# Output projection of a fused gated cross-attention block: first o tiles and a second quarter of wo loaded during the last attention batch

### What is the reference?

```python
# x (8, 112, 512), ctx (8, 375, 512); 16 query heads, 4 key/value heads of 128
q, k, v = layernorm(x) @ wq, layernorm(x) @ wk, layernorm(x) @ wv
k_ctx, v_ctx = ctx @ wk_ctx, ctx @ wv_ctx
q, k, k_ctx = rms_norm(q), rms_norm(k), rms_norm(k_ctx)    # q and k then get rotary positions
probs = softmax(q @ concat(k_ctx, k).T / sqrt(128) + causal_mask_on_self_keys)
o = probs @ concat(v_ctx, v)                               # (8, 112, 16 * 128)
x1 = x + tanh(g_xattn) * (o @ wo)                          # wo (2048, 512)
n = layernorm(x1)
w = top2(sigmoid(n @ gate_w.T) + router_bias)              # scores of the two, normalised
routed = sum_e w[e] * ((silu(n @ W1[e]) * (n @ W3[e])) @ W2[e])
shared = (silu(n @ sw1.T) * (n @ sw3.T)) @ sw2.T
out = x1 + tanh(g_ffn) * (routed + shared)
```

### Which lines change?

The buffers of attention that hold the context and its weights, those that later hold x_rows, raw expert weights and the hidden layer, and one buffer of the feed-forward layer are placed by hand in one region. When the last batch begins, the context parts are no longer read. Then the first two token tiles of o (their batches are stored long before) and the second quarter of wo are loaded into that region; the load of the first quarter moves ahead of the last batch as well. In the output projection the first quarter is split and multiplied in two halves of 2 heads; the load of tile 2's o waits for one split fewer than all, and the filler products at the stage's start are 8, not 14.

```diff
+W1, W2 = NH // NWO * DM, NH // NWO * DM + NH * 128
+WCTX = KT * 2 * KW * 4
+CTX_RAW, CTX_PART = -(-KT * T * 4 // 32) * 32, -(-KT * CR * 4 // 32) * 32
+EARLY = 2 * WCTX + CTX_RAW + 2 * NCT * CTX_PART
+FIRST_HEADS = ((0, 2), (2, 4), (4, 8), (8, 12), (12, 16))
...
+        early = -(-nc.sbuf_base // 32) * 32
+        const_sb("early_region", [128, EARLY // 4])
+
+        def placed(name, shape, offset, dt=F32):
+            assert offset + int(np.prod(shape[1:])) * 4 <= EARLY
+            return nc.alloc_sbuf_tensor_at(name, shape, dt, offset=early + offset)
+
+        raw0 = placed("expert_raw0", [128, EW], 0)
+        hidden = placed("shared_hidden", [128, NJ, NT], EW * 4)
+        wo = {"raw": const_sb("wo_raw0", [128, NH // NWO, DM]), "in": [ctx.enter_context(nc.semaphore(f"wo_in{i}")) for i in range(2)],
+              "next": raw0[:, 0:W1].rearrange("p (h d) -> p h d", h=NH // NWO), "o_in": ctx.enter_context(nc.semaphore("first_o_in")),
+              "o": [raw0[:, W1:W2], hidden[:].rearrange("p j n -> p (j n)")[:, 0:NH * 128]],
...
+            wch = placed("wctx_hi", [128, KT, 2, KW], 0, F32R)
+            wcl = placed("wctx_lo", [128, KT, 2, KW], WCTX, F32R)
+            tiles = {"raw": placed("ctx_raw", [128, KT, T], 2 * WCTX)}
+            tiles["parts"] = [[placed(f"ctx_t_{m}{i}", [128, KT, CR], 2 * WCTX + CTX_RAW + (2 * i + j) * CTX_PART, F32R) for j, m in enumerate(("hi", "lo"))]
...
+            "xg": [placed(f"x_rows{i}", [128, DM], XG + i * DM * 4) for i in range(4)],
...
-            up = {"raw": [dense_sb(f"up_raw{i}", [128, TB]) for i in range(RING)],
+            up = {"raw": [dense_sb(f"up_raw{i}", [128, TB]) for i in range(RING - 1)] + [placed("up_raw2", [128, TB], XG + 2 * DM * 4)],
...
+                def first_loads():
+
+                    HW = NH // NWO
+                    sp.dma_start(wo["raw"][:], io["wo"][:, 0:HW, :]).then_inc(wo["in"][0], 16)
+                    sp.wait_ge(vproj, B * NCT)
+                    for i in range(2):
+                        sp.wait_ge(o_out[i], 16 * 3 * (NKV // 2))
+                    for t in range(2):
+                        sp.dma_start(wo["o"][t].rearrange("p (h l) -> p h l", h=NH), scratch["o"][:, :, t * 128:(t + 1) * 128]).then_inc(wo["o_in"], 16)
+                    sp.dma_start(wo["next"], io["wo"][:, HW:2 * HW, :]).then_inc(wo["in"][1], 16)
...
                 for b in range(B):
+                    if is_last(b):
+                        first_loads()
                     batch(b, b % 2)
-                sp.dma_start(wo["raw"][:], io["wo"][:, 0:NH // NWO, :]).then_inc(wo["in"], 16)
...
                     if is_first(t, 4):
-                        sp.wait_ge(flo, 2 * NW)
+                        sp.wait_ge(flo, 2 * len(FIRST_HEADS) - 3 + t)
...
-                for n in range(NW):
-                    if n >= 2:
-                        sp.wait_ge(wlo, n - 1)
-                    if n:
-                        sp.dma_start(wraw[n % 2], io["wo"][:, n * HW:(n + 1) * HW, :]).then_inc(w_in[n % 2], 16)
-                    cols = slice(n * HW * 128, (n + 1) * HW * 128)
-                    for t in range(2):
-                        sp.dma_start(oraw[t][:, cols].rearrange("p (h l) -> p h l", h=HW), scratch["o"][:, n * HW:(n + 1) * HW, t * 128:(t + 1) * 128]).then_inc(first_in[n], 16)
+                for n in range(2, NW):
+                    sp.wait_ge(wlo, n)
+                    sp.dma_start(wraw[n % 2], io["wo"][:, n * HW:(n + 1) * HW, :]).then_inc(w_in[n % 2], 16)
...
-                for n in range(NW):
+                act.wait_ge(first_in, 32)
+                for first, last in FIRST_HEADS:
+                    n, own = first // HW, slice(first % HW, first % HW + last - first)
                     act.wait_ge(w_in[n % 2], 16 * (n // 2 + 1))
-                    nc.scalar.activation(woh[:, n * HW:(n + 1) * HW, :], wraw[n % 2], ACT.Copy).then_inc(whi, 1)
-                    cols = slice(n * HW * 128, (n + 1) * HW * 128)
-                    act.wait_ge(first_in[n], 32)
+                    nc.scalar.activation(woh[:, first:last, :], wraw[n % 2][:, own, :], ACT.Copy).then_inc(whi, 1)
+                    cols = slice(first * 128, last * 128)
                     for t in range(2):
                         nc.scalar.activation(oh[t][:, cols], oraw[t][:, cols], ACT.Copy).then_inc(fhi, 1)
...
-                for n in range(NW):
-                    dve.wait_ge(whi, n + 1)
-                    nc.vector.tensor_tensor(wol[:, n * HW:(n + 1) * HW, :], wraw[n % 2], f32(woh[:, n * HW:(n + 1) * HW, :]), ALU.subtract).then_inc(wlo, 1)
-                    cols = slice(n * HW * 128, (n + 1) * HW * 128)
+                for i, (first, last) in enumerate(FIRST_HEADS):
+                    n, own = first // HW, slice(first % HW, first % HW + last - first)
+                    if i == 2:
+                        for stored in wo["o_out"]:
+                            dve.wait_ge(stored, 16 * B * NKV // 2)
+                    dve.wait_ge(whi, i + 1)
+                    nc.vector.tensor_tensor(wol[:, first:last, :], wraw[n % 2][:, own, :], f32(woh[:, first:last, :]), ALU.subtract).then_inc(wlo, 1)
+                    cols = slice(first * 128, last * 128)
                     for t in range(2):
-                        dve.wait_ge(fhi, n * 2 + t + 1)
+                        dve.wait_ge(fhi, i * 2 + t + 1)
                         nc.vector.tensor_tensor(ol[t][:, cols], oraw[t][:, cols], f32(oh[t][:, cols]), ALU.subtract).then_inc(flo, 1)
...
-                keep_busy(nc, c, banks[7], 14)
-                for n in range(NW):
-                    pe.wait_ge(wlo, n + 1)
+                keep_busy(nc, c, banks[7], 8)
+                for i, (first, last) in enumerate(FIRST_HEADS):
+                    pe.wait_ge(wlo, i + 1)
                     for t in range(2):
-                        pe.wait_ge(flo, n * 2 + t + 1)
-                        heads(t, t, n * HW, (n + 1) * HW)
+                        pe.wait_ge(flo, i * 2 + t + 1)
+                        heads(t, t, first, last)
```

More of the change, by code:

```diff
@@ L145, in build @@
         }
-        wo = {"raw": const_sb("wo_raw0", [128, NH // NWO, DM]), "in": ctx.enter_context(nc.semaphore("wo_in0")),
+        early = -(-nc.sbuf_base // 32) * 32
[8 more added lines that the diff above has]
+              "o": [raw0[:, W1:W2], hidden[:].rearrange("p j n -> p (j n)")[:, 0:NH * 128]],
               "o_out": [ctx.enter_context(nc.semaphore(f"o_stored{i}")) for i in range(2)]}
         with ExitStack() as attn:
[L149 to L152, removed]
+            wch = placed("wctx_hi", [128, KT, 2, KW], 0, F32R)
+            wcl = placed("wctx_lo", [128, KT, 2, KW], WCTX, F32R)
+            tiles = {"raw": placed("ctx_raw", [128, KT, T], 2 * WCTX)}
+            tiles["parts"] = [[placed(f"ctx_t_{m}{i}", [128, KT, CR], 2 * WCTX + CTX_RAW + (2 * i + j) * CTX_PART, F32R) for j, m in enumerate(("hi", "lo"))]
                               for i in range(NCT)]
@@ L162, in build @@
         x1 = const_sb("x1", [128, NTT, DM])
-        hidden = const_sb("shared_hidden", [128, NJ, NT])
+        XG = EW * 4 + NJ * NT * 4
         routed = {
-            "raw0": const_sb("expert_raw0", [128, EW]),
-            "xg": [const_sb(f"x_rows{i}", [128, DM]) for i in range(2)],
+            "raw0": raw0,
+            "xg": [placed(f"x_rows{i}", [128, DM], XG + i * DM * 4) for i in range(4)],
             "x2_out": [ctx.enter_context(nc.semaphore(f"x2_stored{i}")) for i in range(2)],
@@ L1176, in out_projection @@
         woh, wol = sb("wo_hi", [128, NH, DM], F32R), sb("wo_lo", [128, NH, DM], F32R)
-        spare = routed["raw0"]
         later = hidden[:].rearrange("p j n -> p (j n)")
-        W1, W2 = HW * DM, HW * DM + NH * 128
         assert W2 <= EW
-        wraw = [wo["raw"][:], spare[:, 0:W1].rearrange("p (h d) -> p h d", h=HW)]
-        oraw = [spare[:, W1:W2], later[:, 0:NH * 128]]
+        wraw = [wo["raw"][:], wo["next"]]
+        oraw = wo["o"]
         oh = [sb(f"o_hi{i}", [128, NH * 128], F32R) for i in range(2)]
         ol = [sb(f"o_lo{i}", [128, NH * 128], F32R) for i in range(2)]
-        x = [xg[:] for xg in routed["xg"]]
+        x = [xg[:] for xg in routed["xg"][0:2]]
         st, mv, ve, rstd = sb("st2", [128, 6]), sb("mv2", [128, 2]), sb("ve2", [128, 1]), sb("rstd2", [128, 1])
@@ L1188, in out_projection @@
         rows_out = routed["x2_out"]
-        w_in = [wo["in"], sem("wo_in1")]
-        first_in = [sem(f"first_o_in{n}") for n in range(NW)]
+        w_in, first_in = wo["in"], wo["o_in"]
         fhi, flo = sem("first_o_his"), sem("first_o_los")
@@ L1442, in shared_and_experts @@
         dense.close()
-        xg = routed["xg"] + [sb(f"x_rows{i}", [128, DM]) for i in range(2, NXG)]
+        xg = routed["xg"]
         wuh.append(sb("expert_up_hi1", [128, EU], F32R))
```

### Where does the old version spend its time?

How to read it: one execution, slowest core, us unless ns; L and a number is a source line. 1 busy time by engine, 2 the same in 40 slices (tenths; PEclk the granted TensorE clock), 3 DMA queues, 4 the chain that set the end, 5 groups by cost and what they waited for, 6 DMA issues and landing times. The chain is left out here.

```text
span 908.9 us, 13123 instructions
## 1 busy us (share of the span) xinstructions
PE 851.6 (94%) x4371; PEld 714.5 (79%) x4371; DVE 619.4 (68%) x1238; ACT 477.6 (53%) x901; POOL 381.7 (42%) x473
## 2 busy tenths in 40 slices
PE   6899898689999999999999997879999999999998
PEld 4687666478888888888888886768879988999875
DVE  4457788366767767776776684533358599999955
ACT  3463232256666666666665674422051388888840
POOL 2188888553635353543445231000000275455323
PEclk9999999899999999999999999989999999999999
DMA  8213433532131212131310023744240544222336
GB/s 291 105 71 138 154 126 117 118 108 72 55 81 55 62 50 77 42 95 41 91 46 22 21 66 120 236 124 139 93 145 13 186 128 168 80 84 70 116 102 195
DMA packets 69827, 93.21 MB, mean 103 GB/s; under 512 B 30160, under 2 KB 45312, under 8 KB 67712
## 3 DMA queue, kind: packets, MB, share of 16 engines
q1 hardware_dynamic: 59776, 72.36, 25.2%
q0 software_dynamic: 8976, 18.17, 6.5%
q10 hardware_dynamic: 1008, 1.84, 0.5%
HBM read 102.63 MB, written 27.58 MB: 143 GB/s over the span
## 5 line engine op out<-in xcount | busy, mean ns | idle before, releaser
L833 POOL TENSOR_SCALAR probs<-probs,row_inv 112x487 f32<-112x487 f32 x128 | 86.6, 689 | 163.0 <-DVE row_inv L963 163.0
L899 ACT ACTIVATE probs<-bank,neg_bias,rq 112x487 f32<-112x487 f32 x128 | 96.9, 757 | 67.5 <-DVE neg_bias L979 67.2
L970 DVE CUSTOM_DVE_ANT_0 bank<-bank,mask 112x487 f32<-112x487 f32 x128 | 85.1, 665 | 6.3 <-PE bank L195 5.6
L953 DVE TENSOR_TENSOR p_t_lo<-bank,p_t_hi 125x448 fp32r<-125x448 f32 x128 | 79.0, 617 | 11.5 <-ACT p_t_hi L876 10.0
L193 PE MATMUL bank<-wctx_hi,ctx_t_hi 128*125 128x512 f32 x192 | 78.4, 409 | 7.3 <-PEq L280 6.6
L193 PE MATMUL bank<-w_hi,xt_hi 128*128 128x512 f32 x168 | 69.8, 416 | 13.5 <-DVE rope_b L567 9.9
L876 ACT ACTIVATE p_t_hi<-bank 125x448 fp32r<-125x448 f32 x128 | 69.1, 540 | 19.7 <-PE bank L1054 19.7
L194 PE MATMUL bank<-wctx_lo,ctx_t_hi 128*125 128x512 f32 x192 | 76.6, 399 | 0.0
L195 PE MATMUL bank<-wctx_hi,ctx_t_lo 128*125 128x512 f32 x192 | 76.3, 397 | 0.0
L1054 PEld LDWEIGHTS bank<-ident,probs 112*125 112x125 f32 x512 | 72.0, 188 | 5.3
L1054 PE MATMUL bank<-ident,probs 112*125 112x112 f32 x512 | 74.4, 271 | 0.0
(11 more groups left out here) (253 smaller groups left out, 2320.8 us busy)
## 6 DMA issues: line engine op xcount, KB each, us to landing
wraw<-in_wqkv SPq DMA_DIRECT2D x7, 1024.0 KB, 5.6
q_roped<-q_out SPq DMA_DIRECT2D x28, 256.0 KB, 2.0
q_tok<-q_roped SPq DMA_DIRECT2D x8, 896.0 KB, 5.5
attn_t<-o_t SPq DMA_DIRECT2D x32, 224.0 KB, 2.4
ctx_raw<-in_ctxt SPq DMA_DIRECT2D x8, 750.0 KB, 4.6
expert_rows<-wo_raw SPq DMA_DIRECT2D x21, 256.0 KB, 2.0
expert_raw<-attn_t SPq DMA_DIRECT2D x3, 1024.0 KB, 6.1
up_raw<-in_sw SPq DMA_DIRECT2D x5, 512.0 KB, 6.2
```

Of the source, the lines that this page charges most:

```text
L833: nc.gpsimd.tensor_scalar(p[:, 0:NKEY], p[:, 0:NKEY], ri[:, col:col + 1], 1.0, ALU.mult, ALU.mult).then_inc(normed, 1)
L899: nc.scalar.activation(Pm[(g % 2) * REP + h][:, 0:NKEY], sbank[h % 2][0:L, 0:NKEY], ACT.Exp, bias=nb[:, col:col + 1], scale=c["rq"][:, bas ...
L953: nc.vector.tensor_tensor(pT[g % 2][1][:, :, h * L:(h + 1) * L], pbank[h % 2][0:CR, 0:NKT * L].rearrange("r (t l) -> r t l", t=NKT), f32(p ...
L970: nc.vector.tensor_tensor_reduce(out=scores, in0=scores, in1=mask[:], scale=1.0, scalar=MASKED, op0=ALU.add, op1=ALU.max, accum_out=mx[:, ...
```

### How long did it take before?

| | |
|---|---|
| time, median of 3 runs | 910.67 us (909.36 to 912.45) |
| the profiled execution's own time | 910.77 us |
| its span | 908.9 us |
| TensorE busy | 851.6 us (94%) |
| VectorE busy | 619.4 us (68%) |
| ScalarE busy | 477.6 us (53%) |
| 520 to 558 us (last batch): TensorE busy, DMA share | 35.00 of 38 us, 0.19 |
| 558 to 574 us: TensorE busy, DMA share | 11.53 of 16 us, 0.75 |
| 591 to 600 us: TensorE busy, granted clock | 3.22 of 9 us, 0.62 |
| 600 to 665 us: TensorE busy, granted clock | 64.24 of 65 us, 1.00 |

### What was predicted before the run?

The prediction took TensorE being fed late by loads at the output projection as the bound: 2.6 + 2.9 - 1.0 = 4.5 us, a little more with the load one step earlier, so 910.67 - 4.7 = 906.0 us, range 903.5 to 909.0.

### Faster or slower?

The kernel now needs 0.67% less time.

The changed kernel takes 904.63 us (median of 5, 902.59 to 904.84) against 909.36 us for the kernel before in the same session (median of 5): ratio 0.9933, 95% interval 0.9911 to 0.9954. Run again later (median of 4) it took 902.24 us against 909.48 us, ratio 0.9916 (0.9899 to 0.9932).

The account below looks back on a forecast made before the run.

Parts of the forecast that it names:

- TensorE starts 2.6 us after the stage opens, 2.6 us earlier than before: Output projection's opening: ScalarE starts at 560.7 us, splits half a quarter, and TensorE starts near 563.3 us, 2.6 us earlier.
- the 2.86 us wait for quarter two goes: Output projection, after one quarter of wo: TensorE's 2.86 us wait disappears, since both pieces of data are in memory.
- the 1.0 us set aside for a late third quarter and small operations: Output projection, first two tiles: an allowance of 0.6 us for the third quarter and 0.4 us for extra small operations.
- Tile 2's load leaves as much earlier as TensorE is, 4.7 us: Output projection: the next tile's load of o leaves when the last splits are done, about 579.7 us, before 584.37 us.
- a term for the third quarter: Output projection: wo_raw's reload waits until about 564.8 us, takes 5.1 us, then 4.8 us of splitting; ready near 575 us.
- The 5.8 us wait ahead of tile 2 stays about as long: Output projection: TensorE resumes 12.4 us after tile 2's load is issued, so its 5.8 us wait only comes earlier.
- The shift is carried on to the end: From 600 us TensorE is busy 64.2 of 65 us, so the earlier finish of about 4.7 us carries on.
- The half clock after the wait for tile 2 stays: Output projection: the dip of the granted clock after TensorE's 5.8 us wait stays, only earlier.
- The way to the other side: Last batch: 3 MB of loads delay stores of o, ScalarE then TensorE wait some 6 us; about 912 us; slower 0.04.
- the head of the sum: Output projection, first two tiles: 2.6 us from the earlier start and 2.9 us from the wait gone, less 1.0 us.

### Why the prediction held in direction, and which terms were mis-sized

The main cause of the measured 0.7% (904.63 us after 909.36 us, ratio 0.9933): with the o of the first two tiles and the second quarter of wo already in memory, the third tile (tile 2) starts its product 28.4 us after the output projection opens, against 36.1 and 34.0 us in two traces of the kernel before. From there to the end every kernel takes 310.2 to 311.4 us, plus what a half clock costs it. Both loads are needed for it: with the second quarter of wo loaded late the kernel took 905.6 us and tile 2 started 2.3 us later, with o loaded late 907.5 us and 4.7 us later, beside 902.2 us for the whole change and 909.5 us for none of it. And the early loads are enough: with them, but with the first quarter split in one piece and 14 fillers as before, the kernel took 902.7 us beside 909.6 us (ratio 0.9934).

Positions below are counted from the first filler product of the output projection; against the trace that the prediction was read from unless another is named.

- *TensorE starts 2.6 us after the stage opens, 2.6 us earlier than before, and the 2.86 us wait for quarter two goes.* Right to 0.3 us: it starts after 2.8 us (before: 5.2), and of the 1.0 us set aside for a late third quarter and small operations 0.2 us was spent. It finished the first two tiles 5.0 us earlier, where 4.7 us were forecast.
- *Tile 2's load leaves as much earlier as TensorE is, 4.7 us.* This step failed: it left 6.2 us earlier. The load hangs on VectorE's last splits, not on TensorE. The last of them wait for the fourth quarter of wo, whose load is asked for when quarter two is split. With quarter two in memory that split ended at 567.74 us in place of 573.65 us, the fourth quarter's load left 5.9 us earlier by the trace's clock (567.77 us, from 573.68), and one split fewer is waited for. The third quarter had to come early too, since VectorE goes from its split straight to the fourth's. It took 4.9 us to be in use (564.43 to 569.37 us), where before it took 9.0 us (564.95 to 573.93 us) behind the loads of o and of quarter two. The prediction has a term for the third quarter, which held (ready near 575 us; VectorE was through with it at 574.83 us), and none for the fourth.
- *The 5.8 us wait ahead of tile 2 stays about as long, as TensorE resumes 12.4 us after the load leaves.* This failed with it: the wait was 3.16 us, 2.65 us less, and TensorE resumed after 10.9 us. Of the 2.65 us, 1.2 us come from the load leaving earlier than TensorE is done, and 2.0 us from a load that took 6.1 us in place of 8.1. That second part is not the change's: in another trace of the kernel before the load took 6.3 us and the wait was 3.61 us, so against that trace the wait did stay about as long. A chain that the sum left out takes 0.6 us back: VectorE normalises tile 0 before it comes to tile 2's rest, 3.52 us after it takes tile 0's product, and TensorE follows 2.3 us after that. With the first quarter split in one piece and 14 fillers, tile 2's load left at the same time (17.4 us) and tile 2 still started 1.8 to 1.9 us later, because tile 0 was done 1.8 to 1.9 us later. No run changed VectorE's order, so what another order would give is not shown.
- *The shift is carried on to the end.* In part: tile 2 starts 7.7 us earlier (5.6 us against the other trace of before), and the span ends 5.5 us earlier (6.3 us). At the entry of the feed-forward stage 1.5 us went, where the clock stood at half for some 3.4 us; the other 0.6 us are not placed. The half clock isn't the change's doing: seven of eight traces have it, one of the kernel before among them; the trace that the prediction was read from is the one without.
- *The half clock after the wait for tile 2 stays.* Right for this kernel (granted 0.57 over the first 4 us, 0.59 before).
- *The way to the other side, stores of o held up in the last batch.* It did not come: from 520 to 558 us TensorE was busy 35.00 of 38 us in both traces, with the DMA share up from 0.19 to 0.31.

So the head of the sum was right, and its end was wrong twice over: tile 2's load was held to TensorE's pace, and its length was taken from one trace in which it was unusually long. That 906.0 us still came near 904.63 us, inside the range of 903.5 to 909.0 us, is in part luck: tile 2 came 7.7 us earlier in place of 4.7, and a half clock that the trace of before happened to lack took 1.5 us of it back. The forecast gain of 4.7 us also equals the first session's difference of medians, though the forecast started from 910.67 us, the median of three of the five runs whose median is 909.36 us. The second session's difference was 7.2 us (902.24 us after 909.48 us), with a time below the range.

Of the change's own parts, the split of the first quarter in two, together with the 8 fillers in place of 14, brings nothing that these runs can measure: in one piece with 14 fillers the kernel took 902.7 us (0.9934, 0.991 to 0.9959), the changed one beside its own runs of before 902.2 us (0.9916, 0.9899 to 0.9932). In the traces it does start tile 2 some 1.9 us earlier, and gives 1.7 us back to a half clock that the other kernel was spared. Whether that half clock comes with the split or by chance stays open; one trace of the kernel in one piece doesn't tell.

### What carries over to other kernels?

When a late tile waits for a load, list every chain that leads to its start, the engine's own earlier work in program order too: once the load is early enough, the next chain ends last, and the gain stops there. Follow a load's own release the same way: the one for tile 2 hung on the split of the fourth quarter of wo, and that quarter's load on the split of the second, so loading the second early moved them all, by some 6 us. A prefetch also pays through the loads that no longer queue beside it: here the third quarter of wo was in use 4.9 us after it was asked for, in place of 9.0. Shortening the filler work of TensorE belongs together with what shortens the wait after it: with a whole quarter to split, 8 fillers and a wait of 2.95 us were followed by half clock and 906.7 us, 14 fillers and a wait of 1.57 us by full clock and 902.7 us. Part of these 4 us may be noise, as the intervals of the two ratios meet. And read a wait from two traces before it goes into a sum: the 5.8 us one was 3.6 us in the next.

### What did the runs show of the hardware?

The clock's answer to a wait isn't settled by the wait's length alone. After fillers and then waits of 2.95, 2.64 and 2.10 us TensorE came back at half clock (granted 0.60, 0.57 and 0.57 over the next 4 us, part of them at 0.50, the level of 1.2 GHz), after 1.72, 1.57 and 0.78 us at full (1.00, the level of 2.4 GHz). Yet a wait of 2.86 us after 24 products left it at full, and one of 3.16 or 3.17 us ahead of tile 2 brought half clock in three traces and full clock in a fourth (11 products in the next 4 us against 18). The Trainium skill, in "TensorE: Matmul & The Clock Gate", section "What's actually happening", says that the monitor behind it isn't tied to the kernel's start, and that the point of change differs between runs of the same kernel; the two traces of the kernel before agree with the second at the entry of the feed-forward stage, where one has a half clock and the other none (at its first product too, but there the waits ahead of it differ, 2.10 and 1.72 us).

The same 1 MB load of o (tile 2's), with nothing else asked for on SyncE's queue in the 4 us before it, took from 5.9 to 8.1 us between issue and use in six traces (5.9, 6.1, 6.2, 6.3, 7.5, 8.1). In the one of 8.1 us tile 3's load was asked for 3.0 us before it was in use, so part of its length may be that overlap; but with 1.8 us of such overlap another took 6.2 us. Where this load ended last, the two ends were 2 us in tile 2's start. A single trace's load time is not a constant to build a sum on.
